# A pre-activated attention layer on one core: the probabilities' low half moves to GpSimd, the denominators' sums to VectorE and a PSUM bank

## The chip, the cores and the metric

The kernel runs on one core of a Trainium2 chip. The metric is the device time of that core in microseconds (us), taken from several executions; the profile is of one further execution. A core has TensorE (PE, with its weight loads PEld), VectorE (DVE), ScalarE (ACT), GpSimd (POOL), SyncE (SP, which issues the DMAs here), an SBUF, and a PSUM of eight banks of 128 partitions x 512 float32.

## What is computed

The input is (4, 512, 64, 32) in float32: 4 batches of 2,048 tokens (positions) with 512 channels. A group normalisation stands in front, then:

```python
xp = jnp.transpose(x, (0, 2, 3, 1))
xn = _layernorm(xp, gamma1, beta1)
qkv = xn @ w_qkv + b_qkv
q, k, v = jnp.split(qkv, 3, axis=-1)
...
scores = jnp.einsum('bhqd,bhkd->bhqk', q, k) * scale     # 8 heads of 64
attn = jax.nn.softmax(scores, axis=-1)
o = jnp.einsum('bhqk,bhkd->bhqd', attn, v)
...
o = _layernorm(o, gamma2, beta2)
o = o @ w_out + b_out
o = o + xn                                               # and x + this at the end
```

All of it is float32. The kernel gets there on TensorE by splitting an operand in a high half (rounded to the type fp32r) and a low half (what the rounding left), and by multiplying with both.

## The kernel before

**Tiling.** A batch is done after the other. In each, a head's attention is cut in 32 units (`UNITS`): 4 blocks of 512 queries (q), by 8 steps of 256 keys (j). Unit u is q = u // 8, j = u % 8. A head's 32 units are called a slot here. A loop on each engine runs three times over a pair of heads (`turn`), and the last pair is written out. There is no scheduler: each engine has its program in an order written by hand, and semaphores (`wait_ge`, `then_inc`) join them. So what stands behind a waiting instruction on its engine waits too.

**One unit**, on the engines of the kernel before:

- TensorE (`unit`, from L1050): four matmuls make the scores of two key blocks in two of three PSUM banks (`scores`, L1046 and L1047); four matmuls add probabilities times v of the unit two before (`probs_times_v`, L1027 and L1028, `LAG` = 2) in bank 6; two matmuls make scores for the maxima of a later query block (`scores_for_max`, L994) in banks 4 and 5 (`BANK_MX`), the first in bank 4, the second in bank 5. Then comes a part of a projection (`project`, L974): 4 matmuls of the next head's q and k in units 0-2, 4-6, 8-10 and 12-14; 6 matmuls of v in four units of each slot (24 to 27 in even heads, 16 to 19 in odd ones).
- ScalarE: two exponentials (L539) into `probs`, and a rounded copy `ph` of both (L543). `probs`, `ph` and `pl` have two buffers each, so that the exponentials of unit u wait for `pl` and the denominator's sum of unit u-2.
- VectorE (`unit`): two reductions of the maxima's scores (`reduce_max`, L687), which release banks 4 and 5 (`mx_free`), then the low half `pl` = `probs` - `ph` (L822).
- GpSimd (`unit`): the denominator. `acc` = `acc` + first half of `probs` (L416), then `acc` + second half (L418); at j = 0 one addition of both halves (L413). Two buffers of `acc` by query block.

**Beside the units.** Each time a block's 16 maxima are there, VectorE takes a last minimum (L692), TensorE turns it to a row (`turn_max`, L999, at u = 4, 12, 20, 28), ScalarE copies it (`max_columns`, L505) and SyncE sends it to `q_lm`. Each time a block of queries is done (at u = 2, 10, 18, 26), ScalarE takes the product out (`take_output`, L511), TensorE folds it and sums the denominators over partitions with 16 small matmuls (`fold_output`, L1010 and L1011), and VectorE divides (`take_fold`, L701 and L706, in the next unit). Both the turned maxima and the fold are in bank 7 (`BANK_MISC`), so that the turn waits for the last fold to be read (`o_ready`) and the fold for the last turn (`nm_t_ready`). Behind a part of the projection, ScalarE and VectorE take q and k out in two halves (L485, L486; L668, L670) in units 3, 7, 11 and 15, and v (L492, L499, L677).

At a batch's end the output norm and projection run, beside the start of the next batch's norm.

## Time and profile before

| | us |
|---|---|
| median of 3 executions | 4282.28 |
| lowest, highest | 4265.92, 4284.35 |
| span of the profiled execution, first to last instruction | 4271.9 |
| TensorE busy | 3792.6 (89%) |
| VectorE busy | 3745.2 (88%) |
| GpSimd busy | 3576.7 (84%) |
| ScalarE busy | 2729.4 (64%) |

No time of its own is recorded for the profiled execution beside the span; the median lies 10.4 us above the span, and this is taken as what lies around it. How to read the profile: a group of instructions is a source line with its engine; "idle before" is the time in which the engine had nothing to do just ahead of them, and the arrow names what ended it. Three engines are busy for over 80% of the span, and a matmul's recorded duration (about 0.39 us) overlaps the next one's, so that busy shares alone do not tell which of them sets the pace.

### The profile page before, as it was taken

The numbers are of one execution on the slowest core, as the hardware profiler recorded it, in microseconds if no ns is written. First come the engines' busy times: TensorE is split into PE (matmuls) and PEld (weight loads), VectorE is DVE, ScalarE is ACT, GpSimd is POOL, SyncE is SP. The second block draws the span as 40 slices with busy tenths as digits, with TensorE's granted clock in tenths as the row PEclk, the third lists the DMA queues.
The fourth block names the chain that finished last, engine by engine and source line by source line (L and its number), as shares of the span: only waits on it lengthen the run. The fifth ranks groups of instructions, "written<-read, shape, count | busy, mean of one in ns | idle before, by whom it ended". The sixth has DMA issues, their size and how long they took to land.

```text
span 4271.9 us, 64146 instructions
## 1 busy us (share of the span) xinstructions
PE 3792.6 (89%) x16688; PEld 2890.0 (68%) x16688; DVE 3745.2 (88%) x4590; ACT 2729.4 (64%) x4101; POOL 3576.7 (84%) x1996
## 2 busy tenths in 40 slices
PE   5999999987799999998879999999888999999988
PEld 3676767765577777776657777777665777777656
DVE  6989899988798989898879898989878899898985
ACT  2677777765277767776537777767644776767664
POOL 4799999995489999999449999999936999999992
PEclk8999999998899999998989999999988999999998
DMA  2000000011300000001220000000122000000012
GB/s 95 20 18 21 18 20 18 16 49 68 109 20 18 20 18 22 18 16 58 77 89 20 18 21 18 20 18 16 58 91 77 21 15 22 18 21 17 16 57 69
DMA packets 173112, 151.95 MB, mean 36 GB/s; under 512 B 110736, under 2 KB 127632, under 8 KB 170640
## 3 DMA queue, kind: packets, MB, share of 16 engines
q1 hardware_dynamic: 172688, 147.15, 12.2%
q8 instruction: 163, 2.67, 0.3%
q14 instruction: 261, 2.14, 0.2%
HBM read 65.05 MB, written 48.23 MB: 27 GB/s over the span
## 4 chain that ended last, share of the span: by engine, by line
POOL 37%; issue 27%; PE 23%; DVE 8%; ACT 3%; POOLq 1%; DMA 1%; ACTq 0%; DVEq 0%; SPq 0%
POOL acc L416 27%; POOL acc L418 7%; PE ps L974 5%; PE ps L1027 2%; PE ps L994 2%; PE ps L1028 2%; PE ps L1046 2%; ACT probs L539 2%; POOL acc L413 2%; DVE nm L687 2%; PE ps L1047 2%; PE ps L1010 2%; DVE pl L822 1%; PE ps L1011 1%; PE ps L1145 1%
## 5 line engine op out<-in xcount | busy, mean ns | idle before, releaser
L822 DVE TENSOR_TENSOR pl<-probs,ph 128x1024 fp32r<-128x1024 f32 x1024 | 1678.4, 1639 | 147.9 <-ACT ph L543 106.2
L416 POOL TENSOR_TENSOR acc<-acc,probs 128x512 f32<-128x512 f32 x896 | 1621.4, 1810 | 189.7 <-ACT probs L539 118.4
L539 ACT ACTIVATE probs<-ps 128x512 f32<-128x512 f32 x2048 | 1111.4, 595 | 805.2 <-POOL acc L418 495.2
L418 POOL TENSOR_TENSOR acc<-acc,probs 128x512 f32<-128x512 f32 x896 | 1508.5, 1684 | 70.3
L687 DVE TENSOR_REDUCE nm<-ps 128x1 f32<-128x512 f32 x2048 | 1312.3, 680 | 180.2 <-PE ps L994 164.3
L543 ACT ACTIVATE ph<-probs 128x1024 fp32r<-128x1024 f32 x1024 | 1086.6, 1061 | 186.7 <-PE ps L1028 166.1
L1046 PE MATMUL ps<-q_hh,k_hl 128*128 128x512 f32 x2048 | 861.7, 421 | 122.2 <-ACT probs L539 116.2
L1027 PE MATMUL ps<-ph,v_hl 128*128 128x512 f32 x2048 | 831.4, 406 | 153.2 <-ACT ot L511 122.3
L1028 PE MATMUL ps<-pl,v_hl 128*128 128x512 f32 x2048 | 815.1, 398 | 0.0
L1047 PE MATMUL ps<-q_lm,k_h 128*128 128x512 f32 x2048 | 812.5, 397 | 0.0
L994 PE MATMUL ps<-k_hl,q_hh 128*128 128x512 f32 x2048 | 705.9, 416 | 53.6 <-DVE nm L687 39.2
L1027 PEld LDWEIGHTS ps<-ph,v_hl 128*128 128x128 f32 x2048 | 391.7, 191 | 312.2 <-issue 115.0
L1046 PEld LDWEIGHTS ps<-q_hh,k_hl 128*128 128x128 f32 x2048 | 392.6, 192 | 279.3 <-ACT probs L539 184.3
L994 PEld LDWEIGHTS ps<-k_hl,q_hh 128*128 128x128 f32 x2048 | 392.1, 192 | 243.8 <-DVE nm L687 169.5
L974 PE MATMUL ps<-xh,w_halves 128*128 128x512 f32 x1536 | 504.5, 398 | 28.7 <-DVE xl L863 28.7
L1028 PEld LDWEIGHTS ps<-pl,v_hl 128*128 128x128 f32 x2048 | 392.6, 192 | 76.2
L1047 PEld LDWEIGHTS ps<-q_lm,k_h 128*128 128x128 f32 x2048 | 393.3, 192 | 62.5
L974 PEld LDWEIGHTS ps<-xh,w_halves 128*128 128x128 f32 x1536 | 295.0, 193 | 97.3 <-issue 25.8
L413 POOL TENSOR_TENSOR acc<-probs 128x512 f32<-128x512 f32 x128 | 254.3, 1987 | 77.9 <-ACT probs L539 77.9
L974 PE MATMUL ps<-xl,w_halves 128*128 128x512 f32 x768 | 304.4, 396 | 0.0
L1010 PE MATMUL ps<-fold,ot 128*128 128x64 f32 x1024 | 212.0, 291 | 0.0
L424 POOL TENSOR_TENSOR probs<-probs 128x1024 f32<-128x1024 f32 x8 | 18.9, 2363 | 226.6 <-ACT probs L577 226.6
(105 smaller groups left out, 3263.0 us busy)
## 6 DMA issues: line engine op xcount, KB each, us to landing
xb<-in_x_dram SPq DMA_DIRECT2D x16, 1024.0 KB, 8.0
z_scratch<-xb SPq DMA_DIRECT2D x16, 1024.0 KB, 4.6
q_hh<-q_hh SPq DMA_DIRECT2D x128, 128.0 KB, 2.2
k_h<-k_hl SPq DMA_DIRECT2D x128, 128.0 KB, 2.3
vt<-z_scratch SPq DMA_DIRECT2D x64, 256.0 KB, 3.0
out_dram<-vt SPq DMA_DIRECT2D x64, 256.0 KB, 3.1
o_scratch<-o_st SPq DMA_DIRECT2D x112, 128.0 KB, 2.0
ob<-o_scratch SPq DMA_DIRECT2D x16, 896.0 KB, 8.1
```

The costliest lines, as they stand in the source:

```text
L416: nc.gpsimd.tensor_tensor(acc[:, q % 2, :], acc[:, q % 2, :], two[0], ALU.add).then_inc(acc_step, 1)
L418: nc.gpsimd.tensor_tensor(acc[:, q % 2, :], acc[:, q % 2, :], two[1], ALU.add).then_inc(acc_ready, 1)
L539: e = nc.scalar.activation(probs[:, u % 2, i * W:(i + 1) * W], ps[:, BANK_S[(2 * u + i + 64 * s) % 3], :], ACT.Exp, scale=SCALE).then_inc( ...
L543: nc.scalar.activation(ph[:, u % 2, :], probs[:, u % 2, :], ACT.Copy).then_inc(ph_ready, 1)
L687: nc.vector.tensor_reduce(nm4[:, q % 2, i, kc:kc + 1], ps[:, BANK_MX[n % 2], :], op=ALU.max, axis=AX.X, negate=True).then_inc(mx_free[n % ...
L822: nc.vector.tensor_tensor(pl[:, u % 2, :], probs[:, u % 2, :], ph[:, u % 2, :], ALU.subtract).then_inc(pl_ready, 1)
L974: last = nc.tensor.matmul(ps[:, bank, :], a[:, k, :], x[:, k, w], start=(i == 0), stop=(i == len(terms) - 1))
L994: nc.tensor.matmul(ps[:, BANK_MX[n % 2], :], q_hh[s][:, qs:qs + P], k_hl[s][:, kc * W:(kc + 1) * W], start=True, stop=True).then_inc(mx_fu ...
L1027: nc.tensor.matmul(ps[:, BANK_PV, :], v, ph[:, u % 2, i * W:(i + 1) * W], start=(j == 0 and i == 0), stop=False)
L1028: last = nc.tensor.matmul(ps[:, BANK_PV, :], v, pl[:, u % 2, i * W:(i + 1) * W], start=False, stop=(j == UPB - 1 and i == 1))
L1046: nc.tensor.matmul(ps[:, bank, :], k_hl[s][:, k], q_hh[s][:, w], start=True, stop=False)
L1047: nc.tensor.matmul(ps[:, bank, :], k_h1[s][:, k], q_lm[s][:, w], start=False, stop=True).then_inc(s_ready, 1)
```

## The change

GpSimd takes over the subtraction: one instruction of 128x1024 a unit (`pl`), in place of two additions of 128x512. VectorE takes over the denominator: two instructions of 128x512 a unit (`sum_block`), each after its own exponential, on a running sum that stays in PSUM bank 7, renamed `BANK_ACC`. The first of a block is a copy; the last of a block writes `acc` in SBUF. They stand ahead of the unit's two reductions; the subtraction stood behind them. Since bank 7 is taken, the fold goes to bank 4 and the turned maxima to bank 5, the banks of the maxima's scores. So TensorE now waits, ahead of a fold, for the reduction of bank 4 of that same unit (`mx_free[0]`), and ahead of a turn for the reduction of bank 5 (`mx_free[1]`); ahead of the next unit's matmul into bank 4 it waits for the divided output (`o_ready`), and into bank 5 for the copied row (`nm_t_ready`).

```diff
@@ -43,7 +43,8 @@
 BANK_PROJ = 3
 BANK_MX = [4, 5]
 BANK_PV = 6
-BANK_MISC = 7
+BANK_ACC = 7
+BANK_FOLD, BANK_TURN_MAX = BANK_MX
 
 
 
...
@@ -404,18 +405,9 @@
 
             def unit(slot, u):
 
-                q, j = divmod(u, UPB)
-                pool.wait_ge(e_ready, slot.units * 2 + (2 * u + 2))
-                two = [probs[:, u % 2, i * W:(i + 1) * W] for i in range(2)]
-                if j == 0:
-                    if q > 1 or not slot.first:
-                        pool.wait_ge(fold_full, slot.h * NT + (q - 1))
-                    nc.gpsimd.tensor_tensor(acc[:, q % 2, :], two[0], two[1], ALU.add).then_inc(acc_ready, 1)
-                else:
-                    pool.wait_ge(acc_ready, slot.units + u)
-                    nc.gpsimd.tensor_tensor(acc[:, q % 2, :], acc[:, q % 2, :], two[0], ALU.add).then_inc(acc_step, 1)
-                    pool.wait_ge(acc_step, slot.h * (UNITS - NT) + (u - q))
-                    nc.gpsimd.tensor_tensor(acc[:, q % 2, :], acc[:, q % 2, :], two[1], ALU.add).then_inc(acc_ready, 1)
+                pool.wait_ge(ph_ready, slot.units + (u + 1))
+                pool.wait_ge(pv_done, slot.two_before(u))
+                nc.gpsimd.tensor_tensor(pl[:, u % 2, :], probs[:, u % 2, :], ph[:, u % 2, :], ALU.subtract).then_inc(pl_ready, 1)
 
             def sum_squares(b, ahead, t):
 
...
@@ -691,13 +683,29 @@
                         dve.wait_ge(mx_free[parity], half + (n + 2 - parity) // 2)
                     nc.vector.tensor_reduce(nm[:, q % 2, :], nm4[:, q % 2, :, :], op=ALU.min, axis=AX.X).then_inc(nm_ready, 1)
 
-            def take_fold(h, q, stores, direct=False):
+            def sum_block(slot, u, i):
+
+                q, j = divmod(u, UPB)
+                dve.wait_ge(e_ready, slot.units * 2 + (2 * u + i + 1))
+                p, total = probs[:, u % 2, i * W:(i + 1) * W], ps[:, BANK_ACC, :]
+                if i == 0:
+                    dve.wait_ge(acc_ready, slot.units + u)
+                    if j == 0:
+                        nc.vector.tensor_copy(total, p).then_inc(acc_step, 1)
+                    else:
+                        nc.vector.tensor_tensor(total, total, p, ALU.add).then_inc(acc_step, 1)
+                else:
+                    dve.wait_ge(acc_step, slot.units + (u + 1))
+                    into = acc[:, q % 2, :] if j == UPB - 1 else total
+                    nc.vector.tensor_tensor(into, total, p, ALU.add).then_inc(acc_ready, 1)
+
+            def take_fold(h, q, stores, direct=False, bank=BANK_FOLD):
 
 
 
 
                 dve.wait_ge(fold_full, h * NT + (q + 1))
-                src = ps[:, BANK_MISC, 0:4 * (DH + 1)].rearrange("p (t c) -> p t c", c=DH + 1)
+                src = ps[:, bank, 0:4 * (DH + 1)].rearrange("p (t c) -> p t c", c=DH + 1)
                 nc.vector.reciprocal(rden[:, :], src[:, :, DH]).then_inc(rden_ready, 1)
                 dve.wait_ge(rden_ready, h * NT + (q + 1))
                 if not direct:
...
@@ -814,13 +822,10 @@
                 if u == SPLIT_V and slot.has_pair and not slot.odd:
                     split_v(slot.pair + 1)
 
+                for i in range(2):
+                    sum_block(slot, u, i)
                 for i, (ahead, q, step) in enumerate(max_steps(slot, u)):
                     reduce_max(slot.h + ahead, q, step, slot.mx, slot.mx_half, 2 * u + i)
-
-                dve.wait_ge(ph_ready, slot.units + (u + 1))
-                dve.wait_ge(pv_done, slot.two_before(u))
-                nc.vector.tensor_tensor(pl[:, u % 2, :], probs[:, u % 2, :], ph[:, u % 2, :],
-                                        ALU.subtract).then_inc(pl_ready, 1)
 
             dve.wait_ge(par_in, 80)
             dve.wait_ge(const_ready, 1)
...
@@ -994,11 +999,11 @@
                 nc.tensor.matmul(ps[:, BANK_MX[n % 2], :], q_hh[s][:, qs:qs + P], k_hl[s][:, kc * W:(kc + 1) * W],
                                  start=True, stop=True).then_inc(mx_full, 1)
 
-            def turn_max(h, q):
+            def turn_max(h, q, bank=BANK_TURN_MAX):
                 pe.wait_ge(nm_ready, h * NT + (q + 1))
-                nc.tensor.matmul(ps[0:4, BANK_MISC, 0:P], nm[:, q % 2, :], ident[:, :], start=True, stop=True).then_inc(nm_full, 1)
-
-            def fold_output(slot, q):
+                nc.tensor.matmul(ps[0:4, bank, 0:P], nm[:, q % 2, :], ident[:, :], start=True, stop=True).then_inc(nm_full, 1)
+
+            def fold_output(slot, q, bank=BANK_FOLD):
 
 
 
...
@@ -1007,8 +1012,8 @@
                 pe.wait_ge(acc_ready, slot.units + (q + 1) * UPB)
                 for i in range(4):
                     o, w = i * (DH + 1), slice(i * P, (i + 1) * P)
-                    nc.tensor.matmul(ps[:, BANK_MISC, o:o + DH], ot[:, w], fold[:, :], start=True, stop=True)
-                    last = nc.tensor.matmul(ps[:, BANK_MISC, o + DH:o + DH + 1], acc[:, q % 2, w], ones[:, :],
+                    nc.tensor.matmul(ps[:, bank, o:o + DH], ot[:, w], fold[:, :], start=True, stop=True)
+                    last = nc.tensor.matmul(ps[:, bank, o + DH:o + DH + 1], acc[:, q % 2, w], ones[:, :],
                                             start=True, stop=True)
                 last.then_inc(fold_full, 1)
 
...
@@ -1052,6 +1057,10 @@
                 if u >= LAG or not slot.first:
                     probs_times_v(slot, u - LAG)
                 for i, (ahead, q, step) in enumerate(max_steps(slot, u)):
+                    if i == 0 and folds(slot, u - 1):
+                        pe.wait_ge(o_ready, slot.h * NT + (FOLD[u - 1] + 1))
+                    if i == 1 and turns_max(slot, u - 1):
+                        pe.wait_ge(nm_t_ready, slot.h * NT + (NM_TURN[u - 1] + 1))
                     scores_for_max(slot.h + ahead, s ^ ahead, q, step, slot.mx_half, 2 * u + i)
                 if u in QK_PROJ and slot.has_next:
                     t, part, parts = QK_PROJ[u]
...
@@ -1082,20 +1091,25 @@
                     else:
                         pe.wait_ge(vt_ready, slot.pair * NT + 2 * NT)
                     turn_v(slot.h + 1, slot.pair + slot.odd, t)
-                if u in NM_TURN:
+                if turns_max(slot, u):
                     ahead, q = divmod(NM_TURN[u], NT)
-                    if not ahead or slot.has_next:
-                        if u > AHEAD or not slot.first:
-                            pe.wait_ge(o_ready, slot.h * NT + q_folded(u))
-                        turn_max(slot.h + ahead, q)
-                if u in FOLD and not (slot.first and u == LAG):
-                    q = FOLD[u]
-                    pe.wait_ge(nm_t_ready, slot.h * NT + (q + 2))
-                    fold_output(slot, q)
-
-            def q_folded(u):
-
-                return sum(1 for v, q in FOLD.items() if v < u and q >= 0)
+                    pe.wait_ge(mx_free[1], slot.mx_half + steps_done(slot, u))
+                    turn_max(slot.h + ahead, q)
+                if folds(slot, u):
+                    pe.wait_ge(mx_free[0], slot.mx_half + steps_done(slot, u))
+                    fold_output(slot, FOLD[u])
+
+            def folds(slot, u):
+
+                return u in FOLD and not (slot.first and u == LAG)
+
+            def turns_max(slot, u):
+
+                return u in NM_TURN and (NM_TURN[u] < NT or slot.has_next)
+
+            def steps_done(slot, u):
+
+                return sum(1 for v in range(u + 1) if max_steps(slot, v))
 
             def turn_outputs(b, t, k):
 
...
```

What the cut leaves out gives the prologue of a batch, its last fold and the group sums the bank `BANK_ACC` in place of `BANK_MISC`; the sums of that bank do not run at those times.

On **VectorE**, a unit of the loop over pairs of heads, before (the register instructions between them carry the loop's semaphore values):

```order
L685 REGISTER_ALU
L687 TENSOR_REDUCE nm<-ps 128x1 [waits mx_full]
L685 REGISTER_ALU
L687 TENSOR_REDUCE nm<-ps 128x1 [waits mx_full]
L820 REGISTER_ALU
L822 TENSOR_TENSOR pl<-probs,ph 128x1024 [waits pv_done,ph_ready]
```

and the same engine and place in the changed kernel, where L696 and L700 are the sums and L679 the reduction:

```order
L689 REGISTER_ALU
L696 TENSOR_TENSOR ps<-ps,probs 128x512 [waits acc_ready,e_ready]
L689 REGISTER_ALU
L698 REGISTER_ALU [waits e_ready]
L700 TENSOR_TENSOR ps<-ps,probs 128x512 [waits acc_step]
L677 REGISTER_ALU
L679 TENSOR_REDUCE nm<-ps 128x1 [waits mx_full]
L677 REGISTER_ALU
L679 TENSOR_REDUCE nm<-ps 128x1 [waits mx_full]
```

The reductions moved behind two instructions that wait for this unit's exponentials, and the second sum waits for the first.

On **TensorE**, unit 4 of a head, where the maxima are turned, before:

```order
L994 MATMUL ps<-k_hl,q_hh 128x512 [waits mx_free0]
L994 MATMUL ps<-k_hl,q_hh 128x512 [waits mx_free1]
L1063 ISA
L974 MATMUL ps<-xh,w_halves 128x512 [waits qk_lo]
L974 MATMUL ps<-xh,w_halves 128x512
L974 MATMUL ps<-xl,w_halves 128x512
L974 MATMUL ps<-xh,w_halves 128x512
L998 REGISTER_ALU
L999 MATMUL ps<-ident,nm 4x128 [waits nm_ready]
L1043 REGISTER_ALU
L1046 MATMUL ps<-q_hh,k_hl 128x512 [waits e_ready]
```

and in the changed kernel, where L999 is the maxima's matmul, L979 the projection, L1004 the turn and L1051 the next unit's scores:

```order
L999 MATMUL ps<-k_hl,q_hh 128x512 [waits mx_free0]
L999 MATMUL ps<-k_hl,q_hh 128x512 [waits mx_free1]
L1072 ISA
L979 MATMUL ps<-xh,w_halves 128x512 [waits qk_lo]
L979 MATMUL ps<-xh,w_halves 128x512
L979 MATMUL ps<-xl,w_halves 128x512
L979 MATMUL ps<-xh,w_halves 128x512
L1096 REGISTER_ALU
L1003 REGISTER_ALU [waits mx_free1]
L1004 MATMUL ps<-ident,nm 4x128 [waits nm_ready]
L1048 REGISTER_ALU
L1051 MATMUL ps<-q_hh,k_hl 128x512 [waits e_ready]
```

Between this unit's matmul into bank 5 and the turn there is now a wait for VectorE to have read that bank, and the next unit's scores stand behind it. The fold in units 2, 10, 18 and 26 has the same form with `mx_free0`.

## Rows read from the trace of the kernel before

**Rows 1.** The page: engines, and the granted clock in 40 slices

```profile
PE 3792.6 (89%) x16688; PEld 2890.0 (68%) x16688; DVE 3745.2 (88%) x4590; ACT 2729.4 (64%) x4101; POOL 3576.7 (84%) x1996
...
PEclk8999999998899999998989999999988999999998
```

**Rows 2.** Windows, first attention: length, PE, PEld, DVE, ACT, POOL busy; clock, DMA

```profile
127.70:1031.30 903.60, 823.82 (x3704) 635.85 (x3703) 816.94 (x979) 635.48 (x957) 839.00 (x477) 0.98 0.09 22
```

**Rows 3.** Line 543, 120 to 914 us: count, ns min/median/max, first, last start

```profile
L543 ACT ACTIVATE ph<-probs x225: 1057/1062/1067, 127.7 to 913.0; 128x1024 fp32r<-128x1024 f32 x113
```

**Rows 4.** Waits in total: who waited for whom, us, times, longest us

```profile
ACT probs L539 <- POOL acc L418: 495.2, 371, 2.7
...
PEld ps L1046 <- ACT probs L539: 184.3, 196, 2.6
PEld ps L994 <- DVE nm L687: 169.5, 367, 2.4
```

**Rows 5.** Single lines' durations, ns min/median/max

```profile
L416 POOL TENSOR_TENSOR acc<-acc,probs x896: 1262/2131/2379, 130.3 to 4203.6; 128x512 f32<-128x512 f32 x180
...
L822 DVE TENSOR_TENSOR pl<-probs,ph x1024: 1202/1386/2372, 128.8 to 4206.1; 128x1024 fp32r<-128x1024 f32 x171
```

**Rows 6.** VectorE and GpSimd in order of time: start us, us, idle before

```profile
1508.42 1.27 DVE L687 TENSOR_REDUCE nm<-ps 128x1 f32<-128x512 f32 x2
...
1509.62 1.21 DVE L822 TENSOR_TENSOR pl<-probs,ph 128x1024 fp32r<-128x1024 f32 x1
...
1509.73 2.25 POOL L418 TENSOR_TENSOR acc<-acc,probs 128x512 f32<-128x512 f32 x1
```

**Rows 7.** Line 424, GpSimd's 128x1024 addition with VectorE mostly waiting

```profile
L424 POOL TENSOR_TENSOR probs<-probs x8: 2354/2367/2369, 40.2 to 3219.9; 128x1024 f32<-128x1024 f32 x8
```

**Rows 8.** Groups of instructions: busy us, mean ns, idle before

```profile
L822 DVE TENSOR_TENSOR pl<-probs,ph 128x1024 fp32r<-128x1024 f32 x1024 | 1678.4, 1639 | 147.9 <-ACT ph L543 106.2 <-PE ps L1028 32.0 <-issue 0.7
...
L687 DVE TENSOR_REDUCE nm<-ps 128x1 f32<-128x512 f32 x2048 | 1312.3, 680 | 180.2 <-PE ps L994 164.3 <-issue 9.2
L539 ACT ACTIVATE probs<-ps 128x512 f32<-128x512 f32 x2048 | 1111.4, 595 | 805.2 <-POOL acc L418 495.2 <-PE ps L1047 274.8 <-DVE pl L822 25.8
...
L677 DVE TENSOR_TENSOR v_hl<-ps,v_hl 128x256 fp32r<-128x256 f32 x128 | 52.9, 413 | 0.0
...
L747 DVE SCALAR_TENSOR_TENSOR vt<-ps,bias_y,vt 128x512 f32<-128x512 f32 x64 | 47.6, 745 | 33.6 <-DMA vt<-z_scratch 21.5 <-PE ps L1126 12.2
...
L692 DVE TENSOR_REDUCE nm<-nm 128x4 f32<-128x16 f32 x128 | 21.7, 170 | 14.2
```

**Rows 9.** A fold, in order of time

```profile
1524.80 0.33 PE L1010 MATMUL ps<-fold,ot 128*128 128x64 f32 x2
...
1526.50 0.48 PE L1046 MATMUL ps<-q_hh,k_hl 128*128 128x512 f32 x1
...
1526.67 0.18 DVE L701 RECIPROCAL rden<-ps 128x4 f32<-128x4 f32 x1 [0.22 <-PE ps L1011]
...
1527.01 0.42 DVE L706 TENSOR_TENSOR o_st<-ps,rden 128x256 f32<-128x256 f32 x1 [0.15 <-DVE rden L701]
...
1527.35 0.73 DVE L668 SCALAR_TENSOR_TENSOR q_lm<-ps,b_qk,q_hh 64x512 fp32r<-64x512 f32 x1
...
1528.10 0.76 DVE L670 SCALAR_TENSOR_TENSOR k_hl<-ps,b_qk,k_hl 64x512 fp32r<-64x512 f32 x1
```

**Rows 10.** A turn of the maxima, in order of time

```profile
1505.08 0.38 PE L999 MATMUL ps<-ident,nm 128*4 128x128 f32 x2
...
1505.39 0.50 PE L1046 MATMUL ps<-q_hh,k_hl 128*128 128x512 f32 x1
...
1506.16 1.09 ACT L539 ACTIVATE probs<-ps 128x512 f32<-128x512 f32 x2
```

**Rows 11.** TensorE without a wait

```profile
1508.72 0.39 PE L1027 MATMUL ps<-ph,v_hl 128*128 128x512 f32 x1
...
1509.40 0.39 PE L1028 MATMUL ps<-pl,v_hl 128*128 128x512 f32 x1
```

More of the change, by code:

```diff
@@ L499, in v_halves, with max_columns @@
                 nc.scalar.activation(v_hl[:, s, t * 4:(t + 1) * 4, 0:DH], src, ACT.Copy).then_inc(v_hi, 1)
-            def max_columns(h, q):
+            def max_columns(h, q, bank=BANK_TURN_MAX):
                 act.wait_ge(nm_full, h * NT + (q + 1))
                 act.wait_ge(row_in[(q + 2) % NT], h * 16 if q < 2 else h * 16 + 16)
-                nc.scalar.activation(nm_t[:, q % 2, :], ps[0:4, BANK_MISC, 0:P], ACT.Copy).then_inc(nm_t_ready, 1)
+                nc.scalar.activation(nm_t[:, q % 2, :], ps[0:4, bank, 0:P], ACT.Copy).then_inc(nm_t_ready, 1)
             def take_output(slot, q):
@@ L625, in batch @@
                 act.wait_ge(rows_set, (b + 1) * 4)
-                max_columns(b * HEADS, 0)
+                max_columns(b * HEADS, 0, bank=BANK_ACC)
                 split_qk(b * HEADS + 1)
@@ L775, in group_moments @@
                 dve.wait_ge(gn_sum, b * 2 + (ahead * 2 + 1))
-                nc.vector.tensor_copy(gm[:, :], ps[:, BANK_MISC, 0:NK]).then_inc(gn_dve, 1)
+                nc.vector.tensor_copy(gm[:, :], ps[:, BANK_ACC, 0:NK]).then_inc(gn_dve, 1)
                 dve.wait_ge(gn_dve, b * 4 + (ahead * 4 + 1))
@@ L786, in group_variance @@
                 dve.wait_ge(gn_sum, b * 2 + (ahead * 2 + 2))
-                nc.vector.tensor_scalar(gv[:, :], ps[:, BANK_MISC, 0:NK], EPS, None, ALU.add).then_inc(gn_dve, 1)
+                nc.vector.tensor_scalar(gv[:, :], ps[:, BANK_ACC, 0:NK], EPS, None, ALU.add).then_inc(gn_dve, 1)
             def group_scale(b, ahead):
@@ L914, in batch @@
                 output_norm(b, 2)
-                take_fold(b * HEADS + (HEADS - 1), NT - 1, 0, direct=True)
+                take_fold(b * HEADS + (HEADS - 1), NT - 1, 0, direct=True, bank=BANK_ACC)
                 for half in range(2):
@@ L1136, in group_sums @@
                     pe.wait_ge(gn_dve, b * 4 + (ahead * 4 + 2))
-                nc.tensor.matmul(ps[:, BANK_MISC, 0:NK], avg_g[:, :], (mv[:, :, 0], gs[:, :])[i], start=True, stop=True).then_inc(gn_sum, 1)
+                nc.tensor.matmul(ps[:, BANK_ACC, 0:NK], avg_g[:, :], (mv[:, :, 0], gs[:, :])[i], start=True, stop=True).then_inc(gn_sum, 1)
             def mean(b, ahead, t):
@@ L1202, in batch @@
                     if n == 15:
-                        turn_max(b * HEADS, 0)
+                        turn_max(b * HEADS, 0, bank=BANK_ACC)
                 pe.wait_ge(rows_set, (b + 1) * 4)
@@ L1228, in batch @@
                         if (t, c) == (0, 0):
-                            fold_output(after, -1)
+                            fold_output(after, -1, bank=BANK_ACC)
                 if final:
```

## Prediction, made before the changed kernel was run

> **What bounds the kernel now.** I read the page first, then the windows, then the waits, and last the instructions in order of time. The page [rows 1] has TensorE, VectorE and GpSimd busy for 84 to 89% of the span: none alone is the bound. The windows [rows 2] put 903.6 us of each batch in attention, at a granted clock of 0.98 (2.4 GHz nearly throughout); four batches make 3,614 of the 4271.9 us, so the change is decided there. The copy L543 occurs once a unit: from its first start to its 225th, seven slots later, it is 785.3 us [rows 3], 112.2 us a slot or 3.51 us a unit. The last slot of the batch takes the remaining 118 us.
>
> The waits [rows 4] show a ring. ScalarE's exponentials wait 495.2 us for GpSimd's second addition, and TensorE's scores wait 184.3 us for the exponentials. Behind that stands a collision: GpSimd's addition takes 1262 ns at best and 2131 in the median, VectorE's subtraction 1202 at best and up to 2372 [rows 5]. In order of time, an addition issued 0.11 us behind a subtraction of 1.21 us takes 2.25 us, about the one's length plus the other's [rows 6]. So the two take turns: 1.21 + 2 x 1.28 = 3.8 us of a unit when none runs ahead. The Trainium skill ("SBUF — State Buffer", who interferes with whom) calls this an exclusive lock between a VectorE instruction with two SBUF inputs and a GpSimd one that reads SBUF; by that rule the new sums, with one input in PSUM, would not collide at all. The rows agree for the old pair.
>
> TensorE's own work: four matmuls of 512 columns are 0.68 us from the first start to the last one's [rows 11], 0.227 each. A slot has 320 in its units, 48 for q and k and 24 for v: 392 x 0.227 = 88.8 us. Four folds add 4 x 1.70 (1524.80 to 1526.50) [rows 9] = 6.8, four turns 4 x 0.31 [rows 10] = 1.2, and v's transposes an estimated 2. Sum 98.8 of 112.2 us: TensorE has only 13 us a slot to give.
>
> **GpSimd's part, costed at nothing.** It loses two additions and gets one subtraction of 128x1024. The nearest row is its addition of that shape, 2.37 us [rows 7]; twice the 512 form's 1.26 [rows 5] is an upper bound of 2.5. The cover is the ring that it now stands in: exponentials of two blocks (1.09), rounded copy (1.06), subtraction (2.37) and some 0.2 of handovers are 4.7 us for two units, 2.4 a unit. That is below VectorE's new pace. If the subtraction took over 2.8 us, the ring would pass it.
>
> **VectorE's new unit.** Two sums, then two reductions. For a sum of 512 with one input in PSUM I scale L677, 0.413 us for 256 elements [rows 8]: from L687's 0.680 for 512 [rows 8] to the 1.21 that L822 takes alone for 1,024 [rows 6], 256 elements are 0.265, which gives 0.68; by L687's pace, a next instruction every 0.60 [rows 6], it is 0.71; L747, with three operands, has 0.745. I take 0.69. Writing to PSUM is shown by no row. Bounds: 0.60 (a reduction's pace) and 0.745. The second sum waits for the first; such a handover costs 0.11 (14.2/128, L692 [rows 8]) to 0.15-0.16 [rows 9]. I take 0.10, near the many. Unit: 0.69 + 0.10 + 0.61 + 0.60 + 0.60 = **2.60 us**; 32 are 83.2 us a slot. The old unit was 1.13 + 1.20 = 2.33 and 0.43 of collision (1639 mean [rows 8] against 1.21 alone). The Trainium skill ("VectorE: DVE Perf Modes", the TRN2 errata) has 120 + N cycles for a source in PSUM, an estimate of 0.66 us for the sum. By it the unit would be 2.54 and the slot 1.9 us shorter; no row here has such an instruction alone.
>
> The rest of VectorE's slot: four pairs of q and k remainders at 1.45 (0.75 [rows 9] plus 0.70) = 5.8; v's 4 x 0.41 = 1.6; four divisions from 1526.67 to 1527.35 [rows 9] = 2.7; four minima at 0.17 + 0.11 = 1.1; weight splits, an estimate, 1.0. Sum 12.2.
>
> **The new waits.** *Turn:* TensorE may not start before VectorE has finished the unit's last reduction, and nothing is left for VectorE then. From there: 0.06 to the turn, 0.31 for it, 0.77 from the scores' start to the exponential (1505.39 to 1506.16) [rows 10], 0.60 for that, 0.05 to the sum: 1.8 us idle, 4 x 1.8 = 7.2. *Fold:* it starts when bank 4 is read, while the last reduction (0.60) still runs; the fold takes 1.84 with its last result, so 1.84 + 0.11 - 0.60 = 1.35 idle until the division, 4 x 1.35 = 5.4. Before, both waits ended early, as banks and row were long free. *After them* TensorE has lost its lead: the exponential two units on comes some 0.6 late, where a projection stands ahead of it, I take 3 a slot = 1.8 (bounds 0 and 8 x 0.6 = 4.8). *q and k:* VectorE waits for ScalarE's two copies. It gets there 1.6 us early if it follows TensorE at once and 0 if it lags a unit; I take 0.8, four times = 3.2. *v's projection:* four units with 16 matmuls are 3.63 us of TensorE against 2.60 of VectorE: 4.1, of which I leave 1.5, the rest falling into the waits above. Sum 19.1.
>
> **Sum.** A slot: 83.2 + 12.2 + 19.1 = **114.5 us**, 2.3 more than 112.2. 28 slots with a following head: +64. The last slot of a batch has no maxima from unit 20 on, so that GpSimd's collisions went there without new waits: -2 x 4 = -8. At each end the last subtraction takes 2.37 on GpSimd instead of 1.21: +1.2 x 4 = +5. Prologue and output change nothing; their bank was free either way. 4271.9 + 61 = 4333 against the span, and with the 10.4 around it **4343 us**, 1.4% above the median of 4282.28. In words: the change sets two engines free of each other and gives it back as eight stalls a head of the two engines that are left.
>
> **The rivals.**
> 1. *The lead holds; TensorE becomes the bound (faster).* If VectorE keeps up closely, the waits cost TensorE the least they can: from the scores' start the chain exponential, sums, reductions is 0.77 + 0.60 + 0.05 + 2.60 + 0.08 = 4.1 us, of which TensorE fills 2.27, or 3.17 with a projection: 1.8 or 0.9 a turn, 1.2 or 0.3 a fold. Two of each kind: 5.4 + 3.0 = 8.4. Slot 98.8 + 8.4 = 107.2, 5.0 less: -140, with the -8 and +5 of the ends -143, and 4282 - 143 = **4139**. For it: the 495.2 us of waiting for GpSimd vanish. Against it: q and k's remainders and the fold set VectorE back right ahead of the next turn. It needs stalls below about 17 us a slot to come out ahead at all. 0.35.
> 2. *No difference:* gain and waits balance to 1 us a slot, **4282**. 0.15.
> 3. *As forecast,* 4343. 0.37.
> 4. *The sum in place in PSUM is slow:* 0.745 instead of 0.69 and 0.16 between: 0.17 a unit, 5.4 a slot: 4343 + 151 = **4494**. For it: no row shows a read and a write of the same bank. 0.09.
> 5. *TensorE's clock falls in the new stalls:* between batches, where waits are long, slices show 0.8 to 0.9 [rows 1], in attention 0.98 [rows 2]. At 0.93 the slots' 98.8 us would be 5 longer: **4490**. Stalls of 2.4 to 2.7 us exist now [rows 4] without it. 0.04.
>
> **How the numbers follow.** A measurement of this kernel tells some 0.5% from no change (21 us; the three executions lie 18 apart). Faster are rival 1 and little else: 0.36. Same is rival 2: 0.16. Slower are the rest: 0.48. The forecast's own range: lost lead and the wait for q and k could make a slot 5.0 shorter or 6.2 longer; they will not lie at one end in every slot, so half of each, x 28: 4273 to 4430. The whole one takes in rival 1 at the low end and part of the PSUM price at the high end: 4140 to 4450.
>
> **What would show it.** Right: the subtraction on GpSimd near 2.37 us in minimum and median alike; no wait of the exponentials for the denominator; VectorE's sums near 0.69 with 0.1 between; TensorE's wait for the reductions at the turn 0.9 to 1.8 us, 128 times; VectorE idle some 1.8 behind the turn and 1.35 ahead of the division; slots of about 114.5 us. Wrong: slots under 111 with TensorE busy over 92% (rival 1), sums over 0.74 (rival 4), an attention clock under 0.95 (rival 5), or VectorE waiting for exponentials in units without turn or fold, which would mean that the ring through GpSimd is slower than its 2.4 us.

## The result, and the profile after

| | before | changed |
|---|---|---|
| median, us | 4278.13 | 4433.83 |
| lowest to highest, us | 4265.92 to 4284.35 | 4430.36 to 4436.02 |
| span of the profiled execution, us | 4271.9 | 4431.6 |
| mean granted TensorE clock | 0.962 | 0.950 |

The ratio is 1.0368, with a 95% interval of 1.0349 to 1.0386: 156 us slower, where the forecast was 61 us. The page after, its engines and the granted clock in slices, against [rows 1]:

```profile
PE 3857.3 (87%) x16688; PEld 2948.2 (67%) x16688; DVE 3476.2 (78%) x5614; ACT 2733.5 (62%) x4101; POOL 2635.2 (59%) x1100
...
PEclk8999999998899999999889999999998999999998
```

GpSimd has 942 us less to do and VectorE 269 us less, and the kernel is slower: each engine's share of the span is lower than before. TensorE's time rose by 65 us with the same 16,688 matmuls. The first batch's first seven slots, by windows (columns as in [rows 2]), are 829.1 us in place of the 785.3 of [rows 3], 118.4 us a slot in place of 112.2:

```profile
127.60:956.70 829.10, 741.86 (x3317) 577.55 (x3317) 656.71 (x1072) 553.70 (x833) 531.70 (x224) 0.98 0.08 18
```

The waits in total (who waited for whom, us, times, longest us), against [rows 4]:

```profile
POOL pl L410 <- ACT ph L535: 1438.7, 721, 20.3
ACT probs L531 <- PE ps L1052: 568.9, 501, 6.5
DVE ps L696 <- ACT probs L531: 375.2, 387, 2.5
...
PEld ps L999 <- DVE nm L679: 243.1, 368, 1.7
...
PE ps L1004 <- DVE nm L679: 209.2, 120, 4.1
DVE rden L709 <- PE ps L1016: 181.2, 124, 2.5
PE ps L999 <- DVE nm L679: 97.9, 146, 1.3
...
DVE nm L679 <- PE ps L999: 46.3, 74, 2.7
```

GpSimd (L410) is now the engine that waits. The exponentials (L531) hardly wait for it any more (9.8 us in all) but for TensorE's scores, TensorE waits for the reductions (L679) at the turn (L1004) and ahead of its matmuls for the maxima (L999), and VectorE's first sum (L696) waits for the exponentials. That is a ring of three engines. The wait at L999 is not new, but it grew: 243.1 + 97.9 = 341 us, where the kernel before has 169.5 + 39.2 = 209 at the same place (its L994).

Single lines, ns min/median/max, against [rows 5] and [rows 7]:

```profile
L696 DVE TENSOR_TENSOR ps<-ps,probs x896: 681/700/700, 129.6 to 4367.2; 128x512 f32<-128x512 f32 x180
...
L410 POOL TENSOR_TENSOR pl<-probs,ph x1024: 2340/2397/2814, 128.8 to 4366.7; 128x1024 fp32r<-128x1024 f32 x171
```

Minimum and median lie together: the collision of [rows 6] is gone. So what the change was built on holds, and the price lies elsewhere. The next lines show one turn, TensorE in order of time:

```profile
1357.26 0.39 PE L979 MATMUL ps<-xh,w_halves 128*128 128x512 f32 x1
1359.22 0.47 PE L1004 MATMUL ps<-ident,nm 128*4 128x128 f32 x2 [1.57 <-DVE nm L679]
1359.62 0.80 PE L1051 MATMUL ps<-q_hh,k_hl 128*128 128x512 f32 x1
1360.21 0.63 PE L1052 MATMUL ps<-q_lm,k_h 128*128 128x512 f32 x1
1360.64 0.63 PE L1051 MATMUL ps<-q_hh,k_hl 128*128 128x512 f32 x1
```

and VectorE over the same time:

```profile
1357.81 1.28 DVE L679 TENSOR_REDUCE nm<-ps 128x1 f32<-128x512 f32 x2
1361.51 0.70 DVE L696 TENSOR_TENSOR ps<-ps,probs 128x512 f32<-128x512 f32 x1 [2.42 <-ACT probs L531]
1362.45 0.70 DVE L700 TENSOR_TENSOR ps<-ps,probs 128x512 f32<-128x512 f32 x1 [0.24 <-ACT probs L531]
```

The reader is to see three things. TensorE stands still for 1.57 us until the reductions end. Then VectorE stands still for 2.42 us, until the turn, the scores and the exponential have passed. And the matmuls behind the stall follow each other at 0.43 us instead of 0.23 and last 0.63 instead of 0.39. The granted clock of the stretch ahead of the stall and of the one behind it (the column ahead of the last two) shows why: 1.00, then 0.53, which is 1.2 GHz nearly throughout, so that the scores came late as well.

```profile
1350.00:1357.65 7.65, 7.28 (x35) 5.36 (x34) 6.02 (x11) 4.79 (x7) 4.74 (x3) 1.00 0.23 52
1359.20:1362.70 3.50, 3.48 (x9) 2.60 (x10) 0.95 (x2) 1.46 (x3) 0.00 (x0) 0.53 0.03 5
```

### The profile page after: what moved, and what is told of

Read it like the earlier page. It is cut to its first block, busy times and chain, and to the rows that moved or that the text cites. A ratio compares the mean times of both kernels' runs of the same rounds, so it can differ in the third digit from the quotient of the medians.

```text
span 4431.6 us, 65667 instructions
## 1 busy us (share of the span) xinstructions
PE 3857.3 (87%) x16688; PEld 2948.2 (67%) x16688; DVE 3476.2 (78%) x5614; ACT 2733.5 (62%) x4101; POOL 2635.2 (59%) x1100
## 4 chain that ended last, share of the span: by engine, by line
PE 48%; DVE 24%; issue 17%; ACT 6%; POOL 2%; DVEq 1%; DMA 1%; ACTq 0%; POOLq 0%; SPq 0%
PE ps L979 10%; DVE nm L679 10%; DVE ps L696 6%; PE ps L1051 6%; PE ps L999 5%; PE ps L1032 5%; PE ps L1052 5%; PE ps L1033 5%; ACT probs L531 4%; PE ps L1015 4%; PE ps L1016 2%; POOL pl L410 1%; PE ps L1004 1%; DVE ps L700 1%; PE ps L1159 1%
## 5 line engine op out<-in xcount | busy, mean ns | idle before, releaser
L410 POOL TENSOR_TENSOR pl<-probs,ph 128x1024 fp32r<-128x1024 f32 x1024 | 2438.1, 2391 | 1445.1 <-ACT ph L535 1438.7
L531 ACT ACTIVATE probs<-ps 128x512 f32<-128x512 f32 x2048 | 1112.6, 593 | 585.2 <-PE ps L1052 568.9
L679 DVE TENSOR_REDUCE nm<-ps 128x1 f32<-128x512 f32 x2048 | 1311.8, 682 | 49.8 <-PE ps L999 46.3
L696 DVE TENSOR_TENSOR ps<-ps,probs 128x512 f32<-128x512 f32 x896 | 624.6, 697 | 413.7 <-ACT probs L531 375.2
L1032 PE MATMUL ps<-ph,v_hl 128*128 128x512 f32 x2048 | 848.2, 414 | 45.1 <-ACT ot L503 29.7
L1051 PE MATMUL ps<-q_hh,k_hl 128*128 128x512 f32 x2048 | 863.1, 421 | 25.7 <-issue 21.1
L1033 PE MATMUL ps<-pl,v_hl 128*128 128x512 f32 x2048 | 832.1, 406 | 0.0
L1052 PE MATMUL ps<-q_lm,k_h 128*128 128x512 f32 x2048 | 828.0, 404 | 0.0
L999 PE MATMUL ps<-k_hl,q_hh 128*128 128x512 f32 x2048 | 722.5, 421 | 114.6 <-DVE nm L679 97.9
L700 DVE TENSOR_TENSOR ps<-ps,probs 128x512 f32<-128x512 f32 x896 | 626.9, 700 | 43.2 <-ACT probs L531 8.8
L999 PEld LDWEIGHTS ps<-k_hl,q_hh 128*128 128x128 f32 x2048 | 399.1, 195 | 318.4 <-DVE nm L679 243.1
L979 PE MATMUL ps<-xh,w_halves 128*128 128x512 f32 x1536 | 506.1, 399 | 28.7 <-DVE xl L868 28.7
L1032 PEld LDWEIGHTS ps<-ph,v_hl 128*128 128x128 f32 x2048 | 403.9, 197 | 187.5 <-POOL pl L410 61.6
L1051 PEld LDWEIGHTS ps<-q_hh,k_hl 128*128 128x128 f32 x2048 | 400.9, 196 | 137.2 <-issue 53.7
L1033 PEld LDWEIGHTS ps<-pl,v_hl 128*128 128x128 f32 x2048 | 405.2, 198 | 83.9
L979 PEld LDWEIGHTS ps<-xh,w_halves 128*128 128x128 f32 x1536 | 296.2, 194 | 96.4 <-issue 25.8
L979 PE MATMUL ps<-xl,w_halves 128*128 128x512 f32 x768 | 305.2, 397 | 0.0
L1004 PE MATMUL ps<-ident,nm 128*4 128x128 f32 x256 | 50.2, 278 | 213.9 <-DVE nm L679 209.2
L497 ACT ACTIVATE nm_t<-ps 4x128 fp32r<-4x128 f32 x128 | 34.0, 266 | 304.9 <-PE ps L1004 304.9
```

Of the source, the lines that this page charges most:

```text
L410: nc.gpsimd.tensor_tensor(pl[:, u % 2, :], probs[:, u % 2, :], ph[:, u % 2, :], ALU.subtract).then_inc(pl_ready, 1)
L531: e = nc.scalar.activation(probs[:, u % 2, i * W:(i + 1) * W], ps[:, BANK_S[(2 * u + i + 64 * s) % 3], :], ACT.Exp, scale=SCALE).then_inc( ...
L679: nc.vector.tensor_reduce(nm4[:, q % 2, i, kc:kc + 1], ps[:, BANK_MX[n % 2], :], op=ALU.max, axis=AX.X, negate=True).then_inc(mx_free[n % ...
L696: nc.vector.tensor_tensor(total, total, p, ALU.add).then_inc(acc_step, 1)
L700: nc.vector.tensor_tensor(into, total, p, ALU.add).then_inc(acc_ready, 1)
L979: last = nc.tensor.matmul(ps[:, bank, :], a[:, k, :], x[:, k, w], start=(i == 0), stop=(i == len(terms) - 1))
```

## The experiments

Each ratio is against the kernel before, run beside it on the same chip. Differences in us are between medians of different groups of runs, in which the kernel before has 4278 to 4282 us. "A", "B" and "C" are the theories as the first expectation states them.

**Reductions first.** One move in VectorE's `unit`:

```diff
-                for i in range(2):
-                    sum_block(slot, u, i)
                 for i, (ahead, q, step) in enumerate(max_steps(slot, u)):
                     reduce_max(slot.h + ahead, q, step, slot.mx, slot.mx_half, 2 * u + i)
+                for i in range(2):
+                    sum_block(slot, u, i)
```

> The changed kernel with one thing moved: in VectorE's unit the two reductions of the maxima stand ahead of the two sums again. Theory A (the turn's wait): the loss comes from TensorE waiting at the turn and the fold for reductions that stand behind sums and exponentials. Then the wait ahead of the turn falls from 1.67 us to under 0.7, VectorE has its two sums (1.43 us) to do while the turn and the next scores run, and most of the 156 us comes back: 4270 to 4320. Theory B (VectorE's pace: a unit of 2.66 us in place of 2.33 plus collisions): the stalls only let VectorE catch up; the time stays above 4400. Theory C (the clock): time follows the half-clock stretches in attention (72 us a batch in the changed kernel, 44 before); with shorter stalls they fall back to some 45.

Measured: 4136.23 us, ratio 0.9653 (0.9623 to 0.9683): 298 us less than the changed kernel and faster than the kernel before. The direction is theory A's, but the time is 134 us under the range that it had. The wait at the turn did not fall below 0.7 us either; its median is 1.16 us by the trace, from 1.57. The largest changes are VectorE's (waits of this kernel):

```profile
DVE nm L679 <- PE ps L999: 391.4, 401, 3.9
...
PE ps L1004 <- DVE nm L679: 146.2, 119, 2.8
...
DVE rden L709 <- PE ps L1016: 28.5, 81, 1.3
...
DVE ps L696 <- ACT probs L531: 26.6, 20, 2.4
```

VectorE's wait for the exponentials fell from 375.2 to 26.6 us, and that for the fold from 181.2 to 28.5. Its wait for TensorE ahead of the reductions rose in turn, from 46.3 to 391.4: VectorE is now the one that is early. A fold, in order of time, shows why:

```profile
1323.16 1.29 DVE L679 TENSOR_REDUCE nm<-ps 128x1 f32<-128x512 f32 x2 [1.00 <-PE ps L999]
...
1324.37 0.69 DVE L696 TENSOR_TENSOR ps<-ps,probs 128x512 f32<-128x512 f32 x1
...
1324.55 0.33 PE L1015 MATMUL ps<-fold,ot 128*128 128x64 f32 x2
...
1325.09 0.70 DVE L700 TENSOR_TENSOR ps<-ps,probs 128x512 f32<-128x512 f32 x1
...
1326.43 0.18 DVE L709 RECIPROCAL rden<-ps 128x4 f32<-128x4 f32 x1 [0.64 <-PE ps L1016]
```

The bank is released first, and the two sums then run while TensorE folds. In the changed kernel the sums were already done when TensorE could begin, and VectorE had nothing for that time.

**The turn earlier.** The turn goes ahead of the unit's matmuls into banks 4 and 5, and ScalarE copies its row in the same unit:

```diff
+                if turns_max(slot, u):
+                    ahead, q = divmod(NM_TURN[u], NT)
+                    pe.wait_ge(mx_free[1], slot.mx_half + steps_done(slot, u - 1))
+                    turn_max(slot.h + ahead, q)
                 for i, (ahead, q, step) in enumerate(max_steps(slot, u)):
...
-                    if i == 1 and turns_max(slot, u - 1):
-                        pe.wait_ge(nm_t_ready, slot.h * NT + (NM_TURN[u - 1] + 1))
+                    if i == 1 and turns_max(slot, u):
+                        pe.wait_ge(nm_t_ready, slot.h * NT + (NM_TURN[u] + 1))
```

> The changed kernel with the turn of the maxima moved: it stands ahead of the unit's own two matmuls into banks 4 and 5 (right behind probabilities times v) and so waits for the reduction of the unit before; ScalarE copies the row in the same unit, ahead of its rounded copy, and the matmul into bank 5 waits for it. Sums stay ahead of reductions. Theory A: the wait ahead of the turn (251 us in all) goes nearly to nothing, VectorE's 1.8 us idle behind it too; 32 x 4 x (1.2 to 1.7) = 150 to 220 us less: 4210 to 4280. Theory B: above 4380. Theory C: half-clock stretches in attention fall to some 45 us a batch, worth 28/2 x 4 = 56 us by themselves.

Measured: 4243.05 us, ratio 0.9904 (0.9874 to 0.9934), 191 us less than the changed kernel. That is in theory A's range. The wait ahead of the turn did not go nearly to nothing, though: TensorE still waits 61.1 us there for the last minimum (it had 209.2 for the reductions), and VectorE still waits 228.6 us for exponentials. The mean clock rose from 0.950 to 0.964, so that a part of the 191 us is the clock's:

```profile
DVE ps L696 <- ACT probs L527: 228.6, 334, 3.5
...
PE ps L1004 <- DVE nm L684: 61.1, 55, 2.1
```

**Both moves.**

> Both moves together: reductions ahead of sums, and the turn ahead of the unit's matmuls into banks 4 and 5. Theory A: at least as fast as the better of the two alone; also the fold's wait falls, 4180 to 4240, under the kernel before. Theory B: no gain over 4380. The bound from TensorE's own work is 98.8 us a slot, some 3,900 us in all.

Measured: 4069.43 us, ratio 0.9503 (0.9472 to 0.9534): the fastest kernel of the study, 5% under the kernel before and 111 us under the expected range. Its engines:

```profile
PE 3760.3 (93%) x16688; PEld 2898.7 (71%) x16688; DVE 3463.2 (85%) x5614; ACT 2720.2 (67%) x4101; POOL 2655.3 (65%) x1100
```

VectorE does the same work as in the changed kernel (3463.2 against 3476.2 us) in 364 us less. Theory B had no gain over 4380 us here; that VectorE's amount of work alone sets the time falls with that.

**Old roles, new banks.** GpSimd adds in SBUF and VectorE subtracts behind its reductions, as before; fold and turn stay in banks 4 and 5. The edit puts `unit` of GpSimd and the end of VectorE's `unit` back as they are ahead of the change.

> The changed kernel with the roles put back: GpSimd adds the denominators in SBUF, VectorE subtracts behind its reductions; the fold and the turn stay in banks 4 and 5 with their new waits. Theory A in its strict form (the loss is the banks' waits): slower than the kernel before by the part of the waits that does not need the sums ahead of the reductions; from the scores' start to the last reduction only 0.9 + 0.9 + 0.45 + 0.39 + 1.28 = 3.9 us, of which TensorE fills up to 3.2, so 0.7 to 1.3 a turn, 128 times: 4360 to 4440. Theory B (the roles, VectorE's pace): within 0.5% of the kernel before, 4278.

Measured: 4388.15 us, ratio 1.0244 (1.0212 to 1.0277), inside the expected range: the shared banks with their waits alone cost 106 us. The clock is 0.946 against 0.962, so that a part of this is the clock's too.

**New roles, old banks**, in two orders. The kernel before gets the two new roles, but the running sum stays in SBUF, so that no bank is shared. Beside the changed kernel's `sum_block` the main difference is this (the last sum of a block has no target of its own either):

```diff
-                p, total = probs[:, u % 2, i * W:(i + 1) * W], ps[:, BANK_ACC, :]
+                p, total = probs[:, u % 2, i * W:(i + 1) * W], acc[:, q % 2, :]
```

> The roles swapped as in the changed kernel (GpSimd subtracts, VectorE sums, sums ahead of the reductions), but the sums run in the SBUF buffers of the kernel before, so that fold and turn keep bank 7 and no bank is shared. Both inputs of a sum then lie in SBUF and can collide with GpSimd's subtraction (2.39 us of each unit). If the banks' waits are the loss and the collision small: under 4280. If the collision of two-input instructions is as costly as before (a sum blocked for up to 2.3 us twice a unit, a pace of 2.39 + 1.4 = 3.8 us a unit): 4280 to 4450 in spite of free banks.

> The same with the reductions ahead of the sums. Between this one and the changed kernel with reductions first (4136 us) lies only where the sum runs: SBUF and free banks here, PSUM and shared banks there. If port collisions weigh more than the banks' waits, this one is slower than 4136; if the waits weigh more, faster. I expect slower, 4200 to 4350.

Measured: 5203.2 us (1.2146, 1.2111 to 1.218) with the sums first and 4921.65 us (1.1494, 1.1468 to 1.152) with the reductions first. Both expectations were far too low (4280 to 4450 and 4200 to 4350). Lines of the sums-first kernel, ns min/median/max:

```profile
L695 DVE TENSOR_TENSOR acc<-acc,probs x896: 668/1156/2908, 132.1 to 5148.0; 128x512 f32<-128x512 f32 x180
...
L409 POOL TENSOR_TENSOR pl<-probs,ph x1024: 2337/2547/3481, 131.2 to 5142.9; 128x1024 fp32r<-128x1024 f32 x171
```

A first sum takes 668 ns alone and up to 2908, its own time plus most of one whole subtraction. GpSimd's single instruction is nearly twice as long as its old ones (2337 against 1262 ns at best), and a blocked VectorE instruction can wait that much longer: 2240 ns here, 1170 in the kernel before ([rows 5], 2372 less 1202). The move of the sum to PSUM is therefore what makes the swap pay at all: with the price of the shared banks taken off, it is worth 769 us in the changed order (5203 to 4434) and 785 with the reductions first (4922 to 4136). The slower clock, 0.906 and 0.930, is in these numbers.

**The stall filled.** Five matmuls more ahead of each turn's wait, into a scores' bank that the next scores overwrite. The added wait is for the exponentials of the unit before, which have read that bank:

```diff
+                    if u + 1 < UNITS:
+                        pe.wait_ge(e_ready, slot.units * 2 + (2 * u))
+                        nxt = BANK_S[(2 * (u + 1) + 64 * s) % 3]
+                        qn = (u + 1) // UPB
+                        for _ in range(5):
+                            nc.tensor.matmul(ps[:, nxt, :], k_hl[s][:, 0:P], q_hh[s][:, qn * W:(qn + 1) * W], start=True, stop=True)
                     pe.wait_ge(mx_free[1], slot.mx_half + steps_done(slot, u))
```

> The changed kernel with five matmuls of 512 columns more just ahead of the wait at each turn (not in the last unit of a head), into the scores' bank that is free there and is overwritten by the next scores; 1.13 us of a wait that has 1.57 in the median. They leave the order and the waits alone and keep TensorE at work. If the clock is a large part of the loss (theory C), half-clock stretches in attention fall from some 72 us a batch to under 50 and the time falls by 40 to 60 us, to 4375 to 4395. If it is the wait itself (theory A), the time stays within 20 us of 4434 or rises a little where the wait was shorter than 1.13 us.

Measured: 4390.98 us, ratio 1.0255 (1.0232 to 1.0279), 43 us less than the changed kernel. The mean clock is back at 0.962, the value before. The page:

```profile
PE 3945.4 (90%) x17308; PEld 3025.3 (69%) x17308; DVE 3469.9 (79%) x5614; ACT 2731.6 (62%) x4101; POOL 2637.9 (60%) x1100
```

A kernel with 620 matmuls more is faster, inside the range that theory C had. From span and mean clock, 2 x (1 - clock) x span, the time at half clock can be estimated, as the granted clock is at one of two levels: 325 us before, 443 in the changed kernel, 333 here. So filling took the clock's loss back nearly whole, and some 43 us of the 156 are the clock's share; at most it could be 118 / 2 = 59, if TensorE set the pace all the time. Theory C is right for a part. With the reductions first the same estimate is 289 us, so that up to 77 of that kernel's 298 us came by way of the clock as well; the runs don't part them.

**Reductions first in eight units only**, those with a fold or a turn:

```diff
+                first = u in NM_TURN or u in FOLD
+                if not first:
+                    for i in range(2):
+                        sum_block(slot, u, i)
...
+                if first:
+                    for i in range(2):
+                        sum_block(slot, u, i)
```

> The changed kernel with the reductions ahead of the sums only in the eight units of each head that have a fold or a turn (2, 4, 10, 12, 18, 20, 26, 28), and behind them in the other 24. If the loss lies at the new bank waits alone, this takes all of what reductions-first took everywhere (4136 us, -298): 4130 to 4160. If reductions behind sums also hold up TensorE's matmuls into banks 4 and 5 in plain units (waits that the changed kernel shows there, 341 us in all), it takes about half: 4230 to 4300.

Measured: 4191.29 us, ratio 0.9784 (0.9762 to 0.9806), between the two expectations: the eight units with a fold or a turn give 243 of the 298 us, and the other 24 the 55 on top.

**Short sums.** Each sum has 64 columns in place of 512. The kernel leaves out the denominators of the other columns, so it doesn't compute the layer; it only tells a time:

> The changed kernel with each sum cut from 512 to 64 columns (the denominators of the other columns are left out); order, waits and banks stay. A sum then costs VectorE some 0.25 us in place of 0.70, a unit 1.75 in place of 2.66. If VectorE's pace is what sets the time, 0.9 us a unit come back, up to the bound of TensorE: 4434 - 250 or more, near 4,130 to 4,180. If the turn's wait is what sets it, that wait still falls by the two sums that stand in its chain (0.9 us, 128 times, with the matching part of the fold's), and the time by 120 to 180 us: 4250 to 4310.

Measured: 4092.54 us, ratio 0.9574 (0.9545 to 0.9604), 341 us less: theory A's 4250 to 4310 is missed by far, and it is more than theory B had as well. VectorE's page time fell by 849 us, to 2627.1. By itself this would speak for theory B. But the kernel with both moves has the full sums and is faster still. Both results fit one reading: VectorE's work counts where it stands in the chain from scores to bank release, and shortening it there or moving it out of there does much the same. This is a reading and not shown by itself; short sums with the reductions first, which would part the two, were not run.

**Old roles, the turn earlier.** The second experiment's edit on the fourth's kernel:

> The old roles with the new banks (4388 us), and the turn moved ahead of the unit's matmuls into banks 4 and 5. In that kernel TensorE stood idle ahead of the turns for 180 us. If the shared bank costs only by this wait and the slow clock behind it, the time comes back to within 30 us of the kernel before: 4280 to 4310. If the fold's share counts as much, it stays over 4330.

Measured: 4343.05 us, ratio 1.0166 (1.0132 to 1.02). 45 of the 106 us come back, and the time stays over the 4330 that the expectation had for a fold that counts as much. The exponentials wait more for GpSimd again:

```profile
ACT probs L536 <- POOL acc L419: 323.1, 250, 2.7
...
PEld ps L1026 <- DVE nm L688: 62.4, 73, 2.8
```

It is no clean split: 323.1 us of waits for GpSimd stand here against 180.4 in the fourth experiment's kernel, so a part of what the turn gave back went to the old ring. What remains with the fold's bank (L1026) was not measured by itself.

**The account.** These are the steps between medians, from the kernel before: sharing the banks +106 (to 4388); swapping the roles with the sum in PSUM, in the old place behind the reductions, -252 (to 4136); moving the sums ahead of the reductions +298 (to 4434). Together +152, against the 156 of the result; the medians of the kernel before differ by 4 between the groups of runs. Each step has its share of the clock in it. In another order the steps would have other sizes.

## Why the prediction missed

**What bounds the kernel: right.** The collision was there, and it went with the sum's input in PSUM: sums and subtraction have equal minima and medians. By the rule of the Trainium skill ("SBUF — State Buffer", who interferes with whom) a VectorE instruction with two inputs in SBUF collides with a GpSimd one that reads SBUF, and the kernels with the sum in SBUF agree, with 668 to 2908 ns.

**GpSimd at nothing: right.** The subtraction takes 2.40 us against 2.37, and the ring of 2.4 us a unit does not bind: the exponentials wait 9.8 us for it.

**VectorE's pace: right within 2%, and still too coarse.** A sum takes 0.700 us against 0.69, the second starts 0.034 behind the first against 0.10. Taking the handovers out of the forecast (3.2 a slot), it had 92.2 us of work a slot; the windows show 656.7 / 7 = 93.8. Over 28 slots these 1.6 us are 45 us. The estimate of 0.66 from the Trainium skill ("VectorE: DVE Perf Modes", the TRN2 errata) is 6% under the 0.700 measured. The figure that it is worked out from is for a result in SBUF; the sum that writes there took 0.692, so that the estimate is 5% under that one.

**The new waits: the step that failed.** With the handovers the forecast had 22.3 us of VectorE's idle time a slot, and 118.4 - 93.8 = 24.6 were there. The total is nearer than its terms, because they miss in both directions. By the trace, unit by unit, in the 28 slots with a following head:

| VectorE idle, us a slot | forecast | trace |
|---|---|---|
| first sum of the unit behind a turn | 7.2 | 5.9 |
| first sum in all other units: lost lead, v's projection | 1.8 + 1.5 | 7.2 |
| division behind a fold | 5.4 | 5.6 |
| q and k | 3.2 | 1.9 |
| handover to the second sum | 3.2 | 1.4 |
| reductions; weight splits | 0 | 1.0; 1.0 |

Small waits of some 0.8 us a slot are left out. The turn and the fold, priced from rows, mostly held: behind a turn the median is 1.83 us against 1.8, only in unit 21 there is hardly a wait (0.22). What failed is the term after them, that TensorE "has lost its lead", taken at 3 x 0.6 us a slot, and v's projection, of which only 1.5 us were left: together 3.3 us put down and 7.2 measured, inside the bounds of 4.8 and 4.1 that the prediction had itself. The late exponentials stand in many units, the second one behind a turn and the unit of the fold itself among them. The prediction named such waits in units without turn or fold as a sign of being wrong, with the ring through GpSimd as its cause; the sign came and the cause did not, as the exponentials wait for TensorE's scores (568.9 us) and not for GpSimd (9.8). The order of the reductions is behind them: with the reductions first, the first sum's idle time is 0.05 us a slot.

The sum over a slot came out at 118.4 against 114.5, so that 2.3 us a slot should have been 6.2. As a share of the terms this is small. The forecast was the small difference of two numbers of 112.2 and 114.5, and it took each of its errors in full.

**Rival 5, the clock: judged wrongly.** It had a chance of 0.04 as a case of its own, and was priced as such. That case did not come: its sign was an attention clock under 0.95, and the windows have 0.97 in the first batch's attention against 0.98. But it is a share of every case with a stall at each turn, measured at 43 us. The argument against it was that stalls of 2.4 to 2.7 us stood in [rows 4] without it. Those were the longest of hundreds, 2.7 is ScalarE's and the others are the weight loader's, whereas the new ones come four times a slot with a median of 1.57 and stop the matmuls. In the turn shown above the clock fell behind one of 1.57.

**The last slots and batch ends** were put at -3 us. The last slots gave -1 by the trace, and the stretches between the batches and behind the last one, put at nothing, -12; what shortened them was not followed up. With the slots right, this would have been an error of 10 us. The 10.4 us that were added for what lies around the span are too much: for the changed kernel it is 1.7 us (4433.3 and 4431.6), and most of the 10.4 lies in the spread between executions. The forecast of 61 us does not hang on it.

**Rival 1 has nearly the time of another kernel.** Its 4139 us was worked out for a VectorE that keeps up. With the reductions first VectorE does keep up, and the time is 4136. That the two numbers meet so closely is luck: the chain that rival 1 priced had the sums in it. The prediction took the order of the two pairs as given and priced the waits; it never asked what the order itself cost, though its own chain for the turn (exponential, sums, reductions) had 1.43 us of sums in it that the turn doesn't need. The order is worth 298 us, more than the whole loss.

## What to carry to other kernels

When two engines share a PSUM bank by turns, put the instructions that release it first in their engine's order, and the ones that nobody waits for behind them: they then fill the time of the other engine's use. Swapping roles to end a collision of two engines can pay well, but only where the new work also stands in the right place in its queue; look for the chain that each new wait closes, and list every instruction in it that the waiter doesn't need. Where stalls repeat, count TensorE's slower clock behind them as a part of their price. And when a forecast is the difference of two nearly equal sums, ask first which term is a guess and not a row: here it was the lead that is lost behind a stall.

## What the runs showed of the hardware

- A sum of 512 float32 columns with source and target in the same PSUM bank takes 0.700 us, as much as one into SBUF (0.692), and its dependent successor starts 0.034 us later.
- A copy of 512 float32 columns from SBUF takes 0.684 us into PSUM (682 to 696 ns) and 0.41 at best into SBUF. The copy into SBUF has one input and is still stretched beside GpSimd's subtraction, to 2.24 us; the one into PSUM is not. The lines are L694 in the changed kernel, and its counterpart L693 with the sum in SBUF, with the reductions first and then with the sums first:

```profile
L694 DVE COPY ps<-probs x128: 682/684/696, 126.8 to 4336.4; 128x512 f32<-128x512 f32 x128
```

```profile
L693 DVE COPY acc<-probs x128: 410/419/2018, 128.6 to 4820.8; 128x512 f32<-128x512 f32 x128
```

```profile
L693 DVE COPY acc<-probs x128: 416/1266/2244, 129.2 to 5112.8; 128x512 f32<-128x512 f32 x128
```

- Five matmuls whose results nothing uses, ahead of the wait at 124 turns, bring the mean granted clock from 0.950 to 0.962 and the time down by 43 us.
